# A mixture-of-experts, linear-attention and mixture-of-experts kernel: in the first stage each group's experts are chosen one iteration ahead, the first group is prepared alone, and results and blocks move in longer pieces

### What does this kernel compute?

```python
x = x + 0.5 * ffn(layernorm(x))
x = x + attention(layernorm(x))      # causal linear attention, 16 heads of 8
x = x + 0.5 * ffn(layernorm(x))

def ffn(x):                          # T = 8192, H = 128, E = 8, K = 2, I = 352, IS = 176
    logits = x @ gate_w
    top_v, top_i = top_k(logits, K)
    top_p = softmax(top_v)
    combine[t, top_i] = top_p
    g, u = einsum('th,ehi->tei', x, Wg), einsum('th,ehi->tei', x, Wu)
    d = einsum('tei,eih->teh', silu(g) * u, Wd)
    return einsum('te,teh->th', combine, d) + silu(x @ Sg) * (x @ Su) @ Sd
```

### What was edited?

- The experts of group n+1 are chosen in step n, behind the shared expert's products of group n; step n begins with the positions (TensorE) and the places (VectorE) of group n. ScalarE's row words move with the choice, ahead of the conversion of the rows of group n+2.
- Group 0 is normalized alone, with the gate's and the shared expert's first weights; the moments of groups 2 and 3 are taken ahead of its choice, the deviations of groups 1 to 3 together behind its places. The other small weights (`later_weights`, whose body is moved and not new) are converted on VectorE in step 1, on ScalarE ahead of the first evacuation.
- TensorE's filler products (`keep_warm`) no longer wait for the next group's transposed rows.
- A block's rows and a group's results lie so in DRAM that a partition reads neighbouring rows: 2 rows of 520 B in one piece, 8 results of 512 B in one piece of 4 KB instead of four of 1 KB. A group's results are loaded by one DMA instead of two. The numbers of the result rows follow.

```diff
         def known(g):
 
-            return 2 if g < 2 else 4 if g < 4 else 8 + (g - 4) // 4 * 4
+            return 1 if g == 0 else 4 if g < 4 else 8 + (g - 4) // 4 * 4
...
-                    sp.dma_start(xe[v][:, :, :], routed[bass.ds(at, BLK), :].rearrange("(h p) w -> p h w", p=P)
+                    sp.dma_start(xe[v][:, :, :], routed[bass.ds(at, BLK), :].rearrange("(p h) w -> p h w", p=P)
...
-            def results(g, h):
-                return result[bass.ds(g * (GT * K) + h * (GT * K // 2), GT * K // 2), :].rearrange("(j p k) d -> p j k d", p=P, k=K)
+            def results(g):
+                return result[bass.ds(g * (GT * K), GT * K), :].rearrange("(p j k) d -> p j k d", p=P, k=K)
...
             def load_results(g, u):
 
                 wait(sp, s_combined, g - 1)
-                for h in range(2):
-                    sp.dma_start(Y[u][:, 2 * h:2 * h + 2, :, :], results(g, h)).then_inc(s_Y[u], 16)
+                sp.dma_start(Y[u], results(g)).then_inc(s_Y[u], 16)
...
             def load_last(g, u):
-                for h in range(2):
-                    sp.dma_start(YL[u][:, 2 * h:2 * h + 2, :, :], results(g, h)).then_inc(s_YL[u], 16)
+                sp.dma_start(YL[u], results(g)).then_inc(s_YL[u], 16)
...
             for v in range(ROWS_AHEAD):
-                pool.iota(row[v][:, :, WORDS - 2], [[K * TILE, NJ]], base=(v if v < 2 else v - ROWS_AHEAD) * K * GT, channel_multiplier=K,
+                pool.iota(row[v][:, :, WORDS - 2], [[K, NJ]], base=(v if v < 3 else v - ROWS_AHEAD) * K * GT, channel_multiplier=K * NJ,
...
             def first_ffn(n, v, i=None, b=None):
                 u = v % 2
                 edge = isinstance(n, int)
-                if not edge or n < NG - 1:
+                if not edge or 0 < n < NG - 1:
                     evacuate(n + 1, 1 - u)
                 shared_silu(n, 0)
-                words(n, v, n)
+                if edge and n == 0:
+                    words(0, 0, 0)
                 shared_silu(n, 1)
                 if edge and n == 0:
-                    norm_first(2, 2, 4)
+                    norm_first(1, 1, known(1))
+                    high_first(1, 1)
+                    norm_first(2, 2, known(2))
+                    evacuate(1, 1)
+                if not edge or n < NG - 1:
+                    words(n + 1, (v + 1) % 4, n + 1)
                 if not edge or n < NG - 2:
                     high_first(n + 2, (v + 2) % 4)
                 shared_high(n)
@@ -753,18 +758,20 @@
             act.wait_ge(s_small_weights, 16 * 11)
             act.wait_ge(s_weights_low, 1)
             o = 0
-            for w, n in ((GW, E), (SGW, FS), (SUW, FS), (AW, 3 * D), (PW, D)):
+            for w, n in ((GW, E), (SGW, FS), (SUW, FS)):
+                last = part(w[:, 0, :], small_w[:, o:o + n])
+                o += n
+            last.then_inc(s_gates_high, 1)
+            for w, n in ((AW, 3 * D), (PW, D)):
...
             act.drain().then_inc(s_weights_high, 1)
 
-            norm_first(0, 0, known(0))
-            high_first(0, 0)
-            norm_first(1, 1, known(1))
             evacuate(0, 0)
-            high_first(1, 1)
             groups(act, first_ffn)
...
             pe.wait_ge(s_constants, 1)
-            pe.wait_ge(s_weights_low, 2)
 
             def first_ffn(n, v, i=None, b=None):
                 u = v % 2
                 edge = isinstance(n, int)
-                logits(n, u)
-                if not edge or n < NG - 1:
+                positions(n)
+                if not edge or 0 < n < NG - 1:
                     transposes(n + 1, (v + 1) % 4)
                 gate_up(n, u, 0)
-                positions(n)
                 gate_up(n, u, 1)
+                if edge and n == 0:
+                    transposes(1, 1)
+                if not edge or n < NG - 1:
+                    logits(n + 1, 1 - u)
+                if edge and n == 1:
+                    pe.wait_ge(s_weights_low, 2)
                 if not edge or n > 0:
                     down(n - 1)
-                if not edge or n < NG - 1:
-                    pe.wait_ge(s_xT, n + 2)
+                if not edge or 0 < n < NG - 1:
                     keep_warm(4)
...
             ffn[0] = 0
             transposes(0, 0)
+            pe.wait_ge(s_gates_low, 1)
+            logits(0, 0)
             groups(pe, first_ffn)
...
+            def later_weights():
+
+                dve.wait_ge(s_weights_high, 1)
+                o = E + 2 * FS
+                for w, n in ((AW, 3 * D), (PW, D)):
+                    low(w[:, 1, :], small_w[:, o:o + n], w[:, 0, :], SWT)
...
+                dve.drain().then_inc(s_weights_low, 1)
+
             def first_ffn(n, v, i=None, b=None):
                 u = v % 2
                 edge = isinstance(n, int)
-                choose(n, v, n)
                 place(n, v, n)
                 if edge and n == 0:
-                    dve.wait_ge(s_second_tokens, 32)
-                    moments(2, 2)
-                    moments(3, 3)
-                    deviations(2, 2, 4)
+                    deviations(3, 1, 4)
+                if edge and n == 1:
+                    later_weights()
                 if edge and n == NG - 1:
                     ends()
                     tables()
                 shared(n, 0)
                 shared(n, 1)
+                if edge and n == 0:
+                    row_low(1, 1)
+                    dve.wait_ge(s_tokens, 16 * (NG - 4))
+                    moments(0, 4)
+                if not edge or n < NG - 1:
+                    choose(n + 1, (v + 1) % 4, n + 1)
+                if edge and n == 0:
+                    moments(1, 5)
                 if not edge or n < NG - 2:
                     row_low(n + 2, (v + 2) % 4)
                 if not edge or n > 0:
                     shared_add(n - 1, n - 1)
-                if edge and n == 0:
-                    dve.wait_ge(s_tokens, 16 * (NG - 4))
-                if edge and n < 2:
-                    moments(2 * n, 2 * n + 4)
-                    moments(2 * n + 1, 2 * n + 5)
+                if edge and n == 1:
+                    moments(2, 6)
+                    moments(3, 7)
                 if not edge:
                     moments(b, n + 6)
                 if (edge and n == 1) or b == 3:
@@ -1357,30 +1393,21 @@
 
             ffn[0] = 0
             moments(0, 0)
+            deviations(1, 0, 1)
             moments(1, 1)
-            deviations(2)
+            dve.wait_ge(s_gates_high, 1)
+            o = 0
+            for w, n in ((GW, E), (SGW, FS), (SUW, FS)):
+                last = low(w[:, 1, :], small_w[:, o:o + n], w[:, 0, :], SWT)
+                o += n
+            last.then_inc(s_gates_low, 1)
+            row_low(0, 0)
             dve.wait_ge(s_constants, 1)
-            dve.wait_ge(s_weights_high, 1)
-            o = 0
...
-            dve.drain().then_inc(s_weights_low, 1)
-
             dve.tensor_copy(base[:, :], region0[:, :])
-            row_low(0, 0)
-            row_low(1, 1)
+            dve.wait_ge(s_second_tokens, 32)
+            moments(2, 2)
+            moments(3, 3)
+            choose(0, 0, 0)
             groups(dve, first_ffn)
```

More of the change, by code:

```diff
@@ L213, in macaron @@
         s_phase = sem("s_phase")
+        s_gates_high, s_gates_low = sem("s_gates_high"), sem("s_gates_low")
         s_norm_high, s_norm_low, s_norm_turned, s_xT = sem("s_norm_high"), sem("s_norm_low"), sem("s_norm_turned"), sem("s_xT")
@@ L363, in pads @@
                 for at in ends:
-                    sp.dma_start(routed[bass.ds(at, BLK), :].rearrange("(h p) w -> p h w", p=P),
+                    sp.dma_start(routed[bass.ds(at, BLK), :].rearrange("(p h) w -> p h w", p=P),
                                  pad_rows[:, :, :]).then_inc(s_padded, 16)
@@ L377, in step @@
                         at = sp.value_load(row_i[0:1, bass.ds(m, 1)], min_val=0, max_val=ROWS - BLK)
-                    sp.dma_start(xe[v][:, :, :], routed[bass.ds(at, BLK), :].rearrange("(h p) w -> p h w", p=P)
+                    sp.dma_start(xe[v][:, :, :], routed[bass.ds(at, BLK), :].rearrange("(p h) w -> p h w", p=P)
                                  ).then_inc(s_block_rows[v], 16)
                 return step
-            def results(g, h):
-                return result[bass.ds(g * (GT * K) + h * (GT * K // 2), GT * K // 2), :].rearrange("(j p k) d -> p j k d", p=P, k=K)
+            def results(g):
+                return result[bass.ds(g * (GT * K), GT * K), :].rearrange("(p j k) d -> p j k d", p=P, k=K)
             def load_results(g, u):
                 wait(sp, s_combined, g - 1)
-                for h in range(2):
-                    sp.dma_start(Y[u][:, 2 * h:2 * h + 2, :, :], results(g, h)).then_inc(s_Y[u], 16)
+                sp.dma_start(Y[u], results(g)).then_inc(s_Y[u], 16)
             def load_last(g, u):
-                for h in range(2):
-                    sp.dma_start(YL[u][:, 2 * h:2 * h + 2, :, :], results(g, h)).then_inc(s_YL[u], 16)
```

(52 more changed lines are left out.)

### What did one profiled run look like?

How to read it: one execution, slowest core, us unless ns; L and a number is a source line. 1 busy time by engine, 2 the same in 40 slices (tenths; PEclk the granted TensorE clock), 3 DMA queues, 4 the chain that set the end, 5 groups by cost and what they waited for, 6 DMA issues and landing times.

```text
span 1276.5 us, 32122 instructions
## 1 busy us (share of the span) xinstructions
PE 998.2 (78%) x8972; PEld 746.2 (58%) x8973; DVE 926.6 (73%) x2439; ACT 665.5 (52%) x1459; POOL 848.7 (66%) x876
## 2 busy tenths in 40 slices
PE   2656575999999927788888888888854999999940
PEld 1333344899989924455455455545533888898830
DVE  6778765666667645788888888988864666666747
ACT  4556541555555623465665555654431555555535
POOL 3577773777777845467877777776653677777750
PEclk9799887999999978889999998998976999999985
DMA  9411114222222220001111101100003222222229
GB/s 278 87 54 48 47 51 89 79 73 78 81 74 78 71 69 17 17 32 36 33 33 48 35 33 37 39 22 18 18 24 86 72 76 75 77 78 77 71 91 319
DMA packets 103328, 86.90 MB, mean 68 GB/s; under 512 B 13717, under 2 KB 95055, under 8 KB 103278
## 3 DMA queue, kind: packets, MB, share of 16 engines
q1 hardware_dynamic: 85870, 52.41, 15.3%
q0 software_dynamic: 17408, 33.87, 8.1%
HBM read 45.01 MB, written 43.30 MB: 69 GB/s over the span
## 4 chain that ended last, share of the span: by engine, by line
POOL 22%; issue 22%; PE 20%; DVE 18%; DVEq 9%; ACT 3%; DMA 3%; POOLq 1%; SPq 1%; ACTq 1%
POOL expert_results L484 15%; POOL carrier L482 5%; PE PSUM L888 5%; PE PSUM L785 3%; PE PSUM L786 3%; PE PSUM L787 3%; DVE prod L1290 3%; PE PSUM L890 2%; DVEq L1126 2%; DVE stats L1098 2%; DVE space L1293 1%; DVE which L1132 1%; DVE shT L1076 1%; DVEq L1099 1%; DMA space<-expert_results 1%
## 5 line engine op out<-in xcount | busy, mean ns | idle before, releaser
L484 POOL DMA_INDIRECT expert_results<-ey,eidx x288 | 295.4, 1026 | 71.6 <-issue 69.0
L476 POOL DMA_INDIRECT routed_rows<-row,idx x256 | 252.0, 984 | 73.6 <-issue 70.6
L1076 DVE SCALAR_TENSOR_TENSOR ehT<-eh,ehT 128x768 f16<-128x768 f32 x144 | 138.0, 958 | 152.2 <-ACT ehT L668 152.2
L785 PE MATMUL PSUM<-eT,WGU 128*128 128x256 f16 x864 | 237.2, 274 | 1.6
L663 ACT ACTIVATE esil<-PSUM 128x768 f32<-128x768 f32 x144 | 116.8, 811 | 231.0 <-PE PSUM L787 231.0
L786 PE MATMUL PSUM<-eT,WGU 128*128 128x256 f16 x864 | 236.7, 274 | 0.0
L787 PE MATMUL PSUM<-eT,WGU 128*128 128x256 f16 x864 | 236.7, 274 | 0.0
L498 POOL TENSOR_TENSOR space<-qk,val 128x1152 f32<-128x1152 f32 x64 | 138.2, 2170 | 88.9 <-DVE shift L1119 68.1
L785 PE MATMUL PSUM<-WD,ehT 128*128 x864 | 163.1, 219 | 6.3 <-DVE ehT L1076 5.9
L786 PE MATMUL PSUM<-WD,ehT 128*128 x864 | 161.0, 219 | 0.0
L787 PE MATMUL PSUM<-WD,ehT 128*128 x864 | 160.4, 219 | 0.0
(11 more groups left out here) (192 smaller groups left out, 2375.9 us busy)
## 6 DMA issues: line engine op xcount, KB each, us to landing
xe<-routed_rows SPq DMA_DIRECT2D x144, 130.0 KB, 2.2
space<-expert_results SPq DMA_DIRECT2D x64, 256.0 KB, 3.5
expert_results<-ey,eidx POOLq DMA_INDIRECT x288
X<-in_L_attn_x_dram SPq DMA_DIRECT2D x16, 256.0 KB, 5.2
routed_rows<-row,idx POOLq DMA_INDIRECT x256, 2.3
out_dram<-X SPq DMA_DIRECT2D x16, 256.0 KB, 4.6
routed_rows<-pad_rows SPq DMA_DIRECT2D x24, 130.0 KB, 4.7
space<-in_L_ffn_Wg_dram SPq DMA_DIRECT2D x1, 1408.0 KB, 9.4
```

The lines of the kernel that those rows point to most:

```text
L476: pool.indirect_dma_start(routed, bass.IndirectOffsetOnAxis(ap=idx[u][:, k, j:j + 1], axis=0), row[u][:, j, :], None).then_inc(s_scattered ...
L484: pool.indirect_dma_start(result, bass.IndirectOffsetOnAxis(ap=eidx[u][:, h:h + 1], axis=0), ey[u][:, h, :], None, bounds_check=K * T - 1, ...
L785: pe.matmul(dst, a[0], b[0], start=start, stop=False)
L1076: return dve.scalar_tensor_tensor(out=dst, in0=src, scalar=float(2 ** scale), in1=high, op0=ALU.mult, op1=ALU.subtract)
```

### How long did it take before?

| what | value |
|---|---|
| median of 3 runs | 1277.6 us (1276.62 to 1280.1) |
| the profiled execution's own time | 1278.28 us |
| its span in the trace | 1276.5 us |
| mean granted TensorE clock | 0.913 |
| busy: TensorE, VectorE, GpSimd, ScalarE | 78%, 73%, 66%, 52% |
| first stage, about 0 to 210 us: DMA share from 24 to 207 us | 0.28 |
| experts, 207 to 455 us and 970 to 1215 us: DMA share | 0.26, 0.28 |
| last stage, 1235 to 1277 us: DMA share | 0.94 |

### What was expected?

VectorE's order of work was taken to pace the first stage's scatters, TensorE the expert stages, with DMA 94% busy in the last stage. 1277.6 - 4 (first stage) - 2.5 (last stage) = 1271 us, range 1263 to 1278.

### Did it help?

Run time went up by 0.59%.

| what | before | after |
|---|---|---|
| median, 13 runs each | 1279.57 us (1276.4 to 1290.38) | 1287.78 us (1285.82 to 1291.1) |
| ratio after to before, 95% interval | | 1.0059 (1.0038 to 1.0080) |
| profiled execution, its span | 1278.28 us, 1276.5 us | 1287.06 us, 1285.3 us |
| mean granted TensorE clock | 0.913 | 0.901 |

The kernel became slower by 0.6%, some 8 us. The next fence is GpSimd's timeline of the kernel after, the starts of groups 0, 1, 2, 6 and 10 and the last scatter of the first stage; it answers to the earlier trace rows.

A forecast was written before the change was run, and what follows sets the result against it.

The forecast's parts named there:

- The start of the stage: First stage before the loop: preparing only group 0's needs takes later weights, about 3.8 us, out of VectorE's way.
- The first scatter: GpSimd's first scatter, for group 0 in the first stage: expected near 21 us, where it started at 23.97.
- Group 1: Second group of the first stage: its scatters were to lose the wait behind VectorE's old order.
- group 2's scatter: Start of group 2's scatters in the first stage: placed near 49.5 us, 4.5 us before the 54.01 of the kernel before.
- The later weights: About 3.8 us on VectorE, moved from the first stage's start into iteration 1, where they delay group 2.
- the loop keeps its pace: First stage's loop: saved and added VectorE waits about cancel, so the 4.5 us arrive at the stage's end as 4 us.
- the wait for the positions: First stage's loop: VectorE no longer waits for the positions, a saving about equal to the new wait for converted rows.
- the wait for the converted rows: First stage's loop: ScalarE converts rows behind the chosen group's words, so VectorE waits nearly 1 us in each iteration.
- The strongest way to the other side: First stage's loop: row wait costs 1 us more than positions gave in 14 iterations, ending near 1285 us; slower had 0.10.
- The expert stages: Stages paced by TensorE, with block loads running ahead: longer pieces were to bring nothing there.
- The last stage: 42 us, DMA engines 94% busy: reading results in 4 KB pieces takes a tenth off these reads, 2.5 us.

### Why was the prediction wrong?

The main cause of the slower kernel: in the first stage's loop the new order leaves TensorE nearly quiet for 4.8 us ahead of the shared expert's twelve products. The granted clock of the loop falls from 0.96 and 0.90 to 0.76, and the twelve products take 4.2 to 5.4 us a step, all or a part of them at the 1.2 GHz level, where most steps took 3.0 us before. VectorE, whose choice of experts no longer stands between them, waits 19.1 us for them in eight steps where it waited 0.6 us. The two trips of the loop grew by 18.07 us. With six filler products a step put into that quiet stretch, behind a wait for VectorE, the wait fell to 7.9 us and the trips by 11.2 us, and the kernel took 1275.28 us instead of 1287.78 us: ratio to the kernel before 0.9957 (0.9934 to 0.9980) instead of 1.0059 (1.0038 to 1.0080). So about 11 of the 18 us are the clock's and about 7 us the order's.

Point by point:

- The start of the stage came out near its numbers, in part by luck. The first scatter was put near 21 us and came at 19.51 us. Group 1 was to lose its wait for VectorE, but 3.1 us of the 4.96 us stayed. The two errors pull opposite ways, and group 2's scatter, put near 49.5 us, came at 49.76 us, against 54.01 us before. The later weights came back in step 1, from 33.24 to 36.76 us on VectorE, 3.5 us where 3.8 us were counted.
- The step that failed is "the loop keeps its pace". Two terms were set against each other, the wait for the positions that goes (3.0 us in eight steps) and the wait for the converted rows that comes (6.7 us, 0.84 us a step; nearly 1 us was estimated). Both were real, but they do not cancel. A third term was not in the sum: VectorE's wait for TensorE's shared products. The sum silently took them as hidden and at the length that they had before. This wait grew by 18.5 us: about 7 us because the choice no longer stands between the products, about 11 us because they ran at the lower clock. With the 3.9 us that VectorE saved at the expert weights the trips grew by 18.3 us by the waits, 18.07 us by the starts of the groups. The stage ended 11.18 us later, where 4 us earlier was predicted.
- The clock and the order each cost time without the other. The kernel before without its fillers has a clock of 0.71 and 0.64 in the loop, and its trips grew by 9.8 us in the old order. With the gap filled, and so the clock largely restored, the new order's trips are 94.6 us in sum against 87.7 us before, with the products only 1.4 us longer in sum; the waits differ by 7.3 us for products, 6.6 us for rows, less 3.0 and 3.9 us, which makes 7.0 us. Together the two effects give 16.7 of the 18.07 us, each read from one profile.
- Putting the choice back, with the early part and the long pieces kept, gave 1278.27 us, ratio 0.9977 (0.9954 to 1.0000). The slowdown goes, but the 1271 us of the prediction do not come either. So even without the failed step the sum was too hopeful: in its profile the gain at the start is not carried to the end of the stage, whose last scatter is issued at 209.16 us against 205.35 us.
- The strongest way to the other side was named with about the right time, 1285 us, but for the wrong reason: it let the wait for the rows grow by 1 us a step beyond what the positions gave. That wait came to 0.84 us a step, 0.46 us more than the positions gave; the nearness of the time is luck.
- The expert stages gained nothing, as was said of them: from the first stage's last scatter to the last result scatter it is 1027.83 us before and 1027.38 us after. The last stage was put at 2.5 us less and is 1.9 us shorter, with a DMA share of 0.88 instead of 0.94 in its last 42 us. With the long pieces alone on the kernel before it is 1.2 us shorter, and the time of the whole, ratio 1.0010 (0.9985 to 1.0035), does not resolve it.

The Trainium skill, page "TensorE: Matmul & The Clock Gate", section "HAM oscillation — how this bites in real kernels", tells of a kernel whose bursts of products are each preceded by a wait and each start cold, and advises to restructure the loop so that TensorE stays warm. By that the trace agrees: the first six products of each of the eight steps took 2.5 to 2.8 us where six at the upper level take 1.5 us. What is waited for differs: here it is VectorE, not a DMA, that TensorE waits for ahead of the twelve, 24.7 us in eight steps.

### What carries over to other kernels?

When an engine's work is reordered, redraw the other engines' quiet stretches too: two short pauses of TensorE merged into one long one can halve its clock, and a product that was priced from the trace before then costs twice. Ask of each product that another engine waits for what that engine still has to do meanwhile; the choice between the products was such a cover, and taking it away cost about 7 us of 88 even with the products nearly as fast as before. A wait that is shifted from one place to another is worth nothing by itself; here all four waits in VectorE's step changed, and only their sum with the start and the end of the stage gives the time. If fillers hold the clock, move them with the gap that they are to fill.

### What was not expected of the hardware?

- About 1 us of TensorE work, spread over a quiet stretch of 4.8 us, did not hold the clock; six filler products more in that stretch did. The twelve products took 5.3 us without and 2.8 us with them, in the same step of the same order. Where TensorE still waited 3.9 us behind the fillers, in the step behind VectorE's deviations, the first seven products ran at the lower level again.
- TensorE's waits for VectorE in the eight steps were 36.7 us before and 37.6 us after. Moved from two places in a step to one, they came with a granted clock of 0.76 instead of 0.96 and 0.90.
- The same loop instructions on TensorE, VectorE and ScalarE, in the kernel before and in the kernel before with long pieces, ran the two trips in 87.7 and 92.2 us with clocks of 0.96 and 0.90 against 0.89 and 0.92 (the last in 101 to 146 us). That the long pieces play no part in these 4.5 us is likely but not shown. The kernel before by itself spreads too: its 31 executions run from 1276.34 us with a mean clock of 0.921 to 1290.52 us with 0.902. A gain of 2 us in a kernel of this kind cannot be read from one profile of the whole.
